# A graph layer's joined stage with three table buffers, single turned parts in halves, and its small work placed between the table products

### What does this kernel compute?

```python
N, E, H, HS, RT, NT, L = 6250, 100000, 8, 16, 32, 16, 2
# x [N, 128] float32; src, dst, edge types [E] (sorted by dst); node types [N]
def typed_linear(x, t, W):
    y_all = jnp.einsum('nd,tdo->nto', x, W)
    return jnp.take_along_axis(y_all, t[:, None, None], axis=1)[:, 0]

def edge_softmax(a, dst, n):
    amax = jax.ops.segment_max(a, dst, num_segments=n)
    ex = jnp.exp(a - amax[dst])
    s = jax.ops.segment_sum(ex, dst, num_segments=n)
    return ex / s[dst]

def gt_layer(x, ntype, etype, src, dst, Wk, Wq, Wv, Wa, Watt, Wmsg, pri, skip, g, b):
    n = x.shape[0]
    k = typed_linear(x, ntype, Wk).reshape(n, H, HS)
    q = typed_linear(x, ntype, Wq).reshape(n, H, HS)
    v = typed_linear(x, ntype, Wv).reshape(n, H, HS)
    kT = jnp.einsum('nhd,htdo->nhto', k, Watt)
    vT = jnp.einsum('nhd,htdo->nhto', v, Wmsg)
    kw = kT[src, :, etype]
    m = vT[src, :, etype]
    a = jnp.einsum('ehd,ehd->eh', kw, q[dst]) * pri[:, etype].T / SQRT_D
    att = edge_softmax(a, dst, n)
    msg = (m * att[:, :, None]).reshape(-1, H * HS)
    hag = jax.ops.segment_sum(msg, dst, num_segments=n)
    h = jax.nn.silu(typed_linear(hag, ntype, Wa))
    alpha = jax.nn.sigmoid(skip[ntype])[:, None]
    h = h * alpha + x * (1.0 - alpha)
    mu = jnp.mean(h, axis=-1, keepdims=True)
    var = jnp.mean((h - mu) ** 2, axis=-1, keepdims=True)
    return (h - mu) * jax.lax.rsqrt(var + 1e-05) * g + b
h = x
for l in range(L):
    h = gt_layer(h, ntype, etype, src, dst, Wk[l], Wq[l], Wv[l], Wa[l], Watt[l], Wmsg[l], pri[l], skip[l], ln_g[l], ln_b[l])
return h @ ff_w + ff_b
...
out = _layernorm(x + _L0_gnn_ref(x, ...), axis=-1)
```

### Which lines change?

The joined stage gets three stage buffers, which take the whole of the memory that the attention's row buffers use; before, two buffers took two thirds of it and the turned parts and relation weights the rest. The relation weights and spread parts move to the memory of the sums. To make room, the turned parts (x_spreadT) become single and are renewed in halves of eight heads, and the group buffers of the joined stage (g_inT, g_th, g_h, g_hnT) become single; the closing stage gets its own, double, buffers (o_...). The layer 2 relation weights are loaded after the aggregated rows are stored, not before. The 16 heads of a tile are built and copied in four parts, and the small work of each engine (turning, projecting, keeping q, k and v, gate, residual, norm) stands between the parts. The loop over turns becomes straight code. The computation is the same.

```diff
-LOOP_TURNS = 6
+STAGES = 3
...
-        stage = region_a[:, :].rearrange("p (r t n) -> p r t n", r=2, t=RT)
-        rb16 = region_b[:, :].bitcast(BF16)
+        stage = region[:, :].rearrange("p (r t n) -> p r t n", r=STAGES, t=RT)
...
-        kvq = spare[:, 0:KV_RING * 3 * D].rearrange("p (r n) -> p r n", r=KV_RING)
-        kv_left = spare[:, KV_RING * 3 * D:KV_RING * 3 * D + 4 * D].rearrange("p (r n) -> p r n", r=2)
         q_stage = spare[:, 0:NTILES * D].rearrange("p (c d) -> p c d", c=NTILES)
         rel_f = spare[:, 0:L * 1024].rearrange("p (l n) -> p l n", l=L)
         rel_r = spare[:, 2048:3072]
         rel_p = spare[:, 3072:6144].bitcast(BF16).rearrange("p (l k w n) -> p l k w n", l=L, k=2, w=3)
         rel_pri = spare[:, 6144:6208].rearrange("p (l t) -> p l t", l=L)
-        w_rel = rb16[:, 0:8192].rearrange("p (k n) -> p k n", k=2 * H)
-        x_spread = rb16[:, 8192:12288].rearrange("p (r k w d) -> p r k w d", r=2, k=2 * H, w=PARTS)
-        x_spreadT = rb16[:, 12288:16384].rearrange("p (r k n) -> p r k n", r=2, k=2 * H)
-
-        arena = sb("arena", [P, 6400], F32)
+        w_rel = spare[:, 0:4096].bitcast(BF16).rearrange("p (k n) -> p k n", k=2 * H)
+        x_spread = spare[:, 4096:6144].bitcast(BF16).rearrange("p (r k w d) -> p r k w d", r=2, k=2 * H, w=PARTS)
+        kv_left = spare[:, 6144:6144 + 4 * D].rearrange("p (r k d) -> p r k d", r=2, d=HS)
...
+        g_inT, o = take(arena, 0, GROUP * D, **group_of)
+        g_th, o = take(arena, o, GROUP * D, **group_of)
+        g_h, o = take(arena, o, GROUP * D, **group_of)
+        g_hnT, o = take(arena, o, GROUP * D, **group_of)
         g_hn, o = take(arena, o, 2 * GROUP * D, **pairs)
-        g_hnT, o = take(arena, o, 2 * GROUP * D, **pairs)
-        tile_is_type, o = take(arena, o, SORTED_TILES * NT, "p (i t) -> p i t", t=NT)
+        g_in, o = take(arena, o, 2 * GROUP * D, **pairs)
+        kvq, o = take(arena, o, KV_RING * 3 * D, "p (r n) -> p r n", r=KV_RING)
+        spread_words, o = take(arena, o, 2 * H * P // 2, "p n -> p n")
+        x_spreadT = spread_words.bitcast(BF16).rearrange("p (k n) -> p k n", k=2 * H)
+        g_res, o = take(wqf, NT * 4 * D, 2 * GROUP * D, **pairs)
+        o_in, o = take(region, 0, 2 * GROUP * D, **pairs)
+        o_res, o = take(region, o, 2 * GROUP * D, **pairs)
+        o_x, o = take(region, o, 2 * GROUP * D, **pairs)
+        o_out, o = take(region, o, 2 * GROUP * D, **pairs)
+        o_inT, o = take(region, o, 2 * GROUP * D, **pairs)
+        o_th, o = take(region, o, 2 * GROUP * D, **pairs)
+        o_h, o = take(region, o, 2 * GROUP * D, **pairs)
+        o_hn, o = take(region, o, 2 * GROUP * D, **pairs)
+        o_hnT, o = take(region, o, 2 * GROUP * D, **pairs)
...
+            def group(self, n):
+                return Tile((self.g + n) * GROUP)
+
+        def stage_free(l, tile):
+
+            return tile.n % STAGES, 16 * (tile.n // STAGES) + 16 * l * stage_uses(tile.n % STAGES)
+
+        def stage_uses(r):
+
+            return len(range(r, SORTED_TILES, STAGES))
+
+        STEPS = [Tile(n) for n in range(-4 * GROUP, SORTED_TILES)]
...
+                    load_res(g_res, x_sorted, 0)
+                    load_res(g_res, x_sorted, 1)
+                    sp.wait_ge(agg_stored, 16 * len(AGG_PARTS))
                     relation_weights(1)
-                    sp.wait_ge(agg_stored, 16 * len(AGG_PARTS))
-                    load_res(x_sorted, 0)
-                    load_res(x_sorted, 1)
...
-                for half in range(2):
-                    sp.wait_ge(spread_T[half], TILES * (l + 1))
+                sp.wait_ge(table_psum, 2 * H * TILES * (l + 1))
...
-                                            in_=stage[:, tile.par].rearrange("p t n -> p (t n)"), in_offset=None,
-                                            bounds_check=N - 1, oob_is_err=False).then_inc(table_stored[tile.par], 16)
-
-                for at in range(-4 * GROUP, SORTED_TILES + 1):
-                    tile = Tile(0, at)
+                                            in_=stage[:, tile.n % STAGES].rearrange("p t n -> p (t n)"), in_offset=None,
+                                            bounds_check=N - 1, oob_is_err=False).then_inc(table_stored[tile.n % STAGES], 16)
+
+                for tile in STEPS + [Tile(SORTED_TILES)]:
...
-                else:
-                    act.wait_ge(pad_rows_stored, 16)
-                    act.wait_ge(parts_stored, 16 * 6 * L)
-
-                def evict(tile):
-                    wait(act, table_stored[tile.par], 16 * tile.half + 16 * (TILES // 2) * l)
-                    for k in ACT_HEADS:
-                        act.wait_ge(table_psum, 2 * H * tile.n + (2 * H * l * TILES + k + 1))
-                        nc.scalar.copy(stage[:, tile.par, :, k * HS:(k + 1) * HS],
+
+                def evict(tile, heads):
+                    r, stored_ = stage_free(l, tile)
+                    wait(act, table_stored[r], stored_)
+                    for k in heads:
+                        act.wait_ge(table_psum, 2 * H * (l * TILES + tile.n) + k + 1)
+                        nc.scalar.copy(stage[:, r, :, k * HS:(k + 1) * HS],
                                        bank[TABLE_BANK + k % TABLE_BANKS][:, :].rearrange("p (t o) -> p t o", t=RT)).then_inc(stage_act, 1)
 
                 def turn_hn(tile):
 
-                    act.wait_ge(hnT_psum, tile.g + (l * GROUPS + 1))
-                    wait(act, qkv_psum, tile.n + (l * TILES - GROUP))
-                    nc.scalar.copy(g_hnT[:, tile.gpar], by_tile(bank[SPREAD_BANK[0]])).then_inc(hnT_ready, 1)
+                    act.wait_ge(hnT_psum, l * GROUPS + tile.g + 1)
+                    wait(act, qkv_psum, l * TILES + tile.n)
+                    nc.scalar.copy(g_hnT, by_tile(bank[SPREAD_BANK[1]])).then_inc(hnT_ready, 1)
 
                 def keep_qkv(tile):
 
-                    act.wait_ge(qkv_psum, tile.n + (l * TILES + 1))
-                    wait(act, spread_ready, tile.n + (l * TILES + 1 - KV_RING))
-                    wait(act, q_scattered[tile.k], 16 * (2 * tile.turn + tile.at // KV_RING) + 16 * (TILES // KV_RING) * l)
+                    act.wait_ge(qkv_psum, l * TILES + tile.n + 1)
                     for half in range(2):
-                        wait(act, spread_T[half], tile.n + (l * TILES - 1))
+                        wait(act, spread_T[half], l * TILES + tile.n - 1)
                     heads = bank[QKV_BANK][:, D:3 * D].rearrange("p (k d) -> p k d", d=HS)
                     nc.scalar.copy(x_spread[:, tile.par, :, 0:3, :], bc(heads, 2, 3)).then_inc(upper_ready, 1)
+                    wait(act, spread_ready, l * TILES + tile.n + 1 - KV_RING)
+                    wait(act, q_scattered[tile.k], 16 * (tile.n // KV_RING) + 16 * (TILES // KV_RING) * l)
                     nc.scalar.copy(kvq[:, tile.k], bank[QKV_BANK][:, 0:3 * D]).then_inc(kvq_ready, 1)
...
                 def step(tile):
 
-                    if l == 0 and tile.first and tile.at == 0:
+                    if l == 0 and tile.n == 0:
                         act.wait_ge(prep_done, 1)
-                    group = lambda n: tile.shift(n * GROUP - tile.j)
+                    coming = tile.group(2)
                     if tile.real:
-                        evict(tile)
-                    if tile.j == 1 and group(1).real:
-                        turn_hn(group(1))
+                        evict(tile, ACT_HEADS[0:2])
+                    if tile.j == 1 and tile.group(1).real:
+                        turn_hn(tile.group(1))
+                    if l and tile.j == 3 and tile.group(3).real:
+                        turn_in(tile.group(3))
+                    if l and tile.j == 0 and coming.real:
+                        gate(coming)
+                    if tile.real:
+                        evict(tile, ACT_HEADS[2:4])
+                    if l and tile.j in (1, 2) and coming.real:
+                        scale_res(0, g_res, coming.g, coming.gpar, coming.g // 2, (2 * tile.j - 2, 2 * tile.j - 1))
+                    if tile.real:
+                        evict(tile, ACT_HEADS[4:6])
                     if tile.shift(3).real:
                         keep_qkv(tile.shift(3))
-                    if not l:
-                        return
-                    if tile.j == 3 and group(3).real:
-                        turn_in(group(3))
-                    if tile.j == 0 and group(2).real:
-                        gate(group(2))
-                    if tile.j < 2 and group(2).real:
-                        scale_res(0, group(2).g, group(2).gpar, group(2).ghalf, (2 * tile.j, 2 * tile.j + 1))
-
-                in_turn(act, step)
+                    if tile.real:
+                        evict(tile, ACT_HEADS[6:])
+
+                for tile in STEPS:
+                    step(tile)
...
-                def build(tile):
-
-                    for k in range(2 * H):
-                        if k == 0:
```

(181 more changed lines are left out.)

104 lines of the change are left out of this document (42 added, 62 removed).

### What did one profiled run look like?

The page is one execution under the profiler, slowest core; times in us unless marked ns, Lnnn a source line. Parts: engine busy times, 40 slices in busy tenths (PEclk is TensorE's granted clock), DMA queues, the critical chain, the costliest instruction groups (busy, mean ns, idle before and its releaser), DMA issues.

```text
span 4026.6 us, 64104 instructions
## 1 busy us (share of the span) xinstructions
PE 2584.4 (64%) x14623; PEld 1783.1 (44%) x14624; DVE 2755.9 (68%) x6812; ACT 1745.2 (43%) x3923; POOL 2588.7 (64%) x2658
## 2 busy tenths in 40 slices
PE   0466676746677666666467667646666666666487
PEld 0122232325556555555233333325555555555365
DVE  5555555657777777777567766667777777777654
ACT  0266666633433334343366666643334343434332
POOL 3655555467777777775355555467777777777266
PEclk9988888856667777676688888867776767676555
DMA  3588888654444444545587898844444444444322
GB/s 79 160 341 353 356 363 366 281 154 138 134 135 136 134 138 136 137 135 136 123 362 311 355 371 350 369 130 133 134 135 135 136 136 138 132 139 124 79 72 54
DMA packets 304527, 778.12 MB, mean 193 GB/s; under 512 B 71221, under 2 KB 231973, under 8 KB 291721
## 3 DMA queue, kind: packets, MB, share of 16 engines
q0 software_dynamic: 112720, 651.93, 45.8%
q1 hardware_dynamic: 174093, 121.51, 11.6%
q10 hardware_dynamic: 17408, 1.08, 0.3%
HBM read 336.69 MB, written 569.46 MB: 225 GB/s over the span
## 4 chain that ended last, share of the span: by engine, by line
POOL 41%; DMA 22%; issue 16%; PE 12%; ACT 3%; DVE 3%; SPq 1%; DVEq 0%; POOLq 0%; ACTq 0%
POOL region L730 39%; DMA relation_table<-region,scatter_node 20%; PE bank L986 6%; ACT region L786 3%; POOL node_of_place L599 1%; SPq L459 1%; PE bank L1101 1%; PE bank L1100 1%; DMA region<-relation_table,key_of 1%; DVE sums L1598 1%; PE bank L1145 1%; PE bank L1099 1%; PE bank L1082 1%; POOL sums L612 0%; DVE region L1407 0%
## 5 line engine op out<-in xcount | busy, mean ns | idle before, releaser
L730 POOL DMA_INDIRECT region<-relation_table,key_of x1664 | 1632.2, 981 | 517.5 <-issue 503.9
L1145 PE MATMUL bank<-region,arena 128*128 128x136 f32 x3328 | 748.0, 392 | 425.6 <-DVE region L1583 336.2
L986 PE MATMUL bank<-region 128*128 128x512 bf16 x2048 | 679.9, 466 | 369.7 <-ACT region L786 353.1
L1145 PEld LDWEIGHTS bank<-region,arena 128*128 128x128 f32 x3328 | 637.0, 277 | 519.2 <-DVE sums L1598 278.6
L1407 DVE COPY region<-bank 128x512 f32<-128x512 f32 x896 | 582.7, 687 | 364.6 <-DMA relation_table<-region,scatter_node 283.0
L786 ACT COPY region<-bank 128x512 f32<-128x512 f32 x1152 | 637.8, 588 | 330.2 <-DMA relation_table<-region,scatter_node 231.6
L893 ACT ACTIVATE arena<-iota_free,minus_dst 128x128 f32<-128x128 f32 x1664 | 528.4, 388 | 537.1 <-PE bank L1145 532.0
L1131 PE MATMUL bank<-region_q,arena 128*128 x4992 | 579.4, 281 | 79.4 <-DVE arena L1569 74.6
L1561 DVE TENSOR_TENSOR region<-bank,region 128x512 f32<-128x512 f32 x416 | 287.4, 691 | 470.2 <-DMA region<-relation_table,key_of 451.9
L986 PEld LDWEIGHTS bank<-region 128*128 128x128 bf16 x2048 | 205.5, 102 | 840.5 <-ACT region L786 517.6
L1131 PEld LDWEIGHTS bank<-region_q,arena 128*128 128x128 bf16 x4992 | 506.7, 129 | 143.5 <-issue 90.9
(11 more groups left out here) (235 smaller groups left out, 2879.5 us busy)
## 6 DMA issues: line engine op xcount, KB each, us to landing
arena<-edge_places SPq DMA_DIRECT2D x416, 128.0 KB, 3.2
region<-relation_table,key_of POOLq DMA_INDIRECT x1664, 3.4
arena<-segment_flags SPq DMA_DIRECT2D x104, 128.0 KB, 3.1
sums<-q_rows SPq DMA_DIRECT2D x6, 768.0 KB, 7.8
aggregated_rows<-sums SPq DMA_DIRECT2D x6, 768.0 KB, 5.2
region<-relation_weight_parts SPq DMA_DIRECT2D x32, 128.0 KB, 8.6
x_sorted<-arena SPq DMA_DIRECT2D x16, 256.0 KB, 10.4
sums<-x_sorted SPq DMA_DIRECT2D x16, 256.0 KB, 11.6
```

What stands on the lines that cost most here:

```text
L730: pool.indirect_dma_start(out=rows[:, block_.r, q * QUAD + s], out_offset=None, in_=table, in_offset=bass.IndirectOffsetOnAxis(ap=key_of[: ...
L986: nc.tensor.matmul(bank[TABLE_BANK + k % TABLE_BANKS][:, :], x_spreadT[:, tile.par, k, :], w_rel[:, k, :], start=True, stop=True).then_inc ...
L1145: ins = nc.tensor.matmul(bank[SUM_BANK[q % 2][pair]][:, s * SUMC:(s + 1) * SUMC], onehots[:, at, 2 * pair + s], rows[:, block_.r, slot, RH ...
```

### How long did it take before?

| what | value |
|---|---|
| median of 3 runs | 4025.08 us (4021.05 to 4028.0) |
| the profiled execution's own time | 4028.41 us |
| its span | 4026.6 us |
| mean granted TensorE clock | 0.748 |
| busy: PE, DVE, ACT, POOL | 64%, 68%, 43%, 64% |
| first and last table scatter, layer 1 | 181.6 us, 810.5 us |
| first and last table scatter, layer 2 | 2002.7 us, 2646.6 us |
| DMA moved | 778.12 MB |

### What did the forecast say?

With the landing out of the refill loop, DMA rate and engine pace were to bound the joined stages. Gains of 73 and 61 us, less 14 us, gave 4025 - 120 = 3905 us, between 3840 and 3970 us.

### What happened to the run time?

Run time went down by 2.8%.

| | before | after |
|---|---|---|
| median of 8 runs | 4023.07 us (4018.72 to 4031.57) | 3911.16 us (3901.11 to 3917.39) |
| ratio, 95% interval | | 0.9719 (0.9705 to 0.9733) |
| span of the profiled execution | 4026.6 us | 3904.9 us |
| mean granted TensorE clock | 0.748 | 0.761 |
| first table scatter, layer 1 | 181.6 us | 196.4 us |

The spans are those of one profiled execution each, so they differ by 121.7 us where the medians differ by 111.9 us. By these marks the 121.7 us are: a later start +14.8, joined stage of layer 1 -65.6 (from first scatter to first gather, 636.1 to 570.5), the stretch from there to layer 2's first scatter +4.0, joined stage of layer 2 -63.5 (649.7 to 586.2), and everything after it -11.4.

What follows compares the result with a forecast made beforehand.

Steps and rivals of the forecast that it cites:

- 73 and 61 us: Joined stages: layer 1 falls to 563 us (73 us less), layer 2 to 589 us (61 us less).
- 14 us had been taken back: Allowance of 14 us for a lower clock and for weights loaded later at layer 2's start.
- the landing in the refill loop of every tile: Joined stages: a buffer is refilled only after its scatter lands, DMA then fed by one scatter; a third buffer removes this.
- tiles with few nodes: Joined stages: such tiles send little, and two buffers do not even this out; no size given.
- The DMA limit: Joined stage of layer 1: about 228 MB, which at 411 GB/s takes 555 us.
- 8.8 and 9.2 us a tile: Joined stages: engines' pace with small work between products, 8.8 in layer 1, 9.2 in layer 2, where DVE has the norm.
- strongest way to the other side: Joined stages: single buffers make engines wait, clock 0.5 gives 10.2 us a tile, ending at 4045 us; chance of slower 0.08.
- A lower clock for a denser PE: Joined stages: a denser PE sees a lower clock; part of the 14 us taken back.
- relation weights loaded later in layer 2: Layer 2's start: weights loaded later may cost a few microseconds; part of the 14 us taken back.
- the rest of the kernel as unchanged: Attention and closing stage: they stay as they are.

### Why was the prediction right, and what in it was wrong?

3905 us was predicted, between 3840 and 3970 us, and 3911.16 us was measured, 2.8% less than before (0.9719, 0.9705 to 0.9733). The sum holds in part because terms were right and in part by luck. In the two profiled executions the two joined stages, from the first table scatter to the attention's first gather, became 65.6 and 63.5 us shorter, 129 us together, where 73 and 61 us, 134 us together, were predicted. The starts of the two stages cost 18.8 us in all (14.8 and 4.0 us), where 14 us had been taken back, for other losses. These two misses, 10 us together, were met by an 11.4 us shorter rest that nobody predicted; so 121.7 us came of it in those two executions, and 111.9 us between the medians.

**The main cause: the third stage buffer.** With the changed kernel cut back to two stage buffers the time was 4196.29 us; with two buffers and each engine's small work put back behind the tile's products, 4048.62 us (1.0046 of before); with three buffers in that same order, 3885.01 us (0.9631). So in the old order of work the third buffer alone is worth 1.0046 - 0.9631 = 4.15%, 167 us, and the two joined stages show the same 167 us: 632.5 to 551.8 us and 644.8 to 558.7 us from first to last table scatter. It does so by keeping the DMA engines fed: their share between 300 and 700 us is 0.85 at 346 GB/s with two buffers in the old order (the columns are start:end, length, busy of PE, PEld, DVE, ACT, POOL, granted clock, DMA share, GB/s), and 0.99 at 406 GB/s with three:

```profile
300.00:700.00 400.00, 270.31 (x1365) 116.67 (x1366) 228.61 (x351) 242.78 (x438) 217.96 (x232) 0.85 0.85 346
```

**Where the DMA stood idle before.** The prediction gave two reasons: the landing in the refill loop of every tile, after which the DMA engines are fed by one scatter alone; and tiles with few nodes, which it mentioned last and gave no price. The traces put the loss on the second. DMA in 40 slices of 10 us between 300 and 700 us, in the kernel before:

```profile
DMA  9992999399939993999998399999969995999699
GB/s 369 428 383 120 400 424 396 125 427 410 419 141 374 433 394 145 383 429 407 426 426 346 96 433 433 404 403 421 424 265 420 428 406 180 419 402 406 225 413 369
```

The same with three buffers and the small work last:

```profile
DMA  9999999999999899998999999999999999999998
GB/s 427 415 395 397 418 389 394 395 419 408 424 406 398 359 404 411 421 406 363 382 399 395 420 421 405 427 421 404 425 391 418 405 416 411 421 410 419 424 423 346
```

And two windows of the kernel before:

```profile
330.00:340.00 10.00, 8.80 (x41) 3.55 (x41) 8.19 (x14) 8.31 (x16) 5.17 (x6) 0.83 0.30 120
340.00:370.00 30.00, 19.91 (x100) 8.68 (x99) 15.35 (x25) 16.64 (x31) 16.65 (x19) 0.83 0.99 406
```

Two buffers fed the DMA engines fully through a run of full tiles, 0.99 at 406 GB/s. The holes stand at 330, 370, 410, 450, 520, 590, 630 and 670 us, and the tiles that hold 5, 4, 20, 5, 1, 60, 31 and 37 nodes of 128 (the last tile of a type) were issued at 325, 367, 405, 445, 519, 589, 627 and 669 us: each hole follows one of them, in the same order, and no tile with 100 or more nodes has one. Such a tile's scatter is over almost at once, and the full tile behind it could not be filled before the full tile ahead of it had landed, since these two share a buffer; then hardly anything was in flight for the 6.8 to 7.5 us of its filling. At the first hole the scatter ahead landed at 316.48 + 13.09 = 329.57 us and the next full one was issued at 336.46 us, 6.9 us later:

```profile
316.48 13.09 DMA relation_table<-region,scatter_node
...
336.46 12.19 DMA relation_table<-region,scatter_node
```

Layer 2 of the kernel before shows the same, in slices of 10 us from 2060 to 2460 us; the tiles of 5, 5, 4, 20, 5, 1 and 60 nodes were issued there at 2109, 2149, 2192, 2234, 2275, 2347 and 2422 us:

```profile
DMA  9999929994799759994999399999919999999799
GB/s 412 370 423 385 440 78 419 401 401 156 315 376 371 295 223 375 422 382 191 401 425 365 129 393 430 399 354 423 438 50 422 401 434 405 412 391 395 290 383 385
```

With three buffers that tile has a buffer that came free one tile sooner, and the holes are gone. So the step that failed in this part is the landing in every tile's loop: through full tiles two buffers already kept the DMA engines full.

**The DMA limit was right.** It was worked out as 228 MB at the 411 GB/s of the best 20 us of the kernel before, 555 us a stage. With three buffers and the small work last, the stages took 559.2 and 566.1 us to the first gather, the marks of that sum (551.8 and 558.7 us to the last scatter), at 406 and 407 GB/s, and when each scatter of layer 2 carried half a row in that order, its stage fell to 515.4 us: the DMA rate is the bound there. The Trainium skill, Perfetto Trace Analysis, section Roofline, puts the practical ceiling of a single active trn2 core at the aggregate of its 16 DMA engines, about 435 GB/s, and not at its share of the memory's bandwidth, 358 GB/s; by that rule a rate above 358 GB/s is normal, and the trace agrees, with 407 GB/s at a share of 0.99.

**What failed: the small work between the products was taken as harmless.** The prediction used the 8.6 us a tile from the end of layer 1's stage, where the small work still stood last, and set 8.8 and 9.2 us a tile for the new order; the changed kernel took 563.0/63 = 8.9 and 578.8/63 = 9.2 us. The figures came out close, but not for the reason given (the norm on VectorE in layer 2): VectorE's norm work is the same in every kernel here, and with three buffers and the old order layer 2 took 558.7/63 = 8.9 us a tile, held by the DMA rate; with its scatters halved as well it took 515.4/63 = 8.2 us. What bounds layer 2 of the changed kernel is a round of two engines that wait for each other, each with its instructions in a fixed order. Halving its scatters left its stage at 574.6 us, with a DMA share of 0.55, so the DMA is not what it waits for. The chain of waits in layer 2's full stretch says the same: the table scatter held 65.6% of it before and 17.9% in the changed kernel, the products (L986 and L992) 19.2% and 32.4%. In layer 1 the scatter still held 36.9% of the changed kernel's chain (300 to 700 us), so both limits show there. The two chains of layer 2:

```profile
by line: DMA relation_table<-region,scatter_node 65.6%; PE bank L986 19.2%; ACT region L786 7.4%; issue 6.3%; PE bank L1007 0.7%; PE bank L1016 0.4%; DVE region L1407 0.3%; ACT sums L804 0.3%; ACTq L785 0.2%; ACT region L803 0.2%; DVE regio
...
by line: PE bank L992 32.4%; DMA relation_table<-region,scatter_node 17.9%; issue 10.0%; ACT region L789 8.6%; PE bank L1013 7.1%; PE bank L1022 6.2%; ACT arena L807 4.2%; DVE arena L1440 3.7%; DVE region L1417 3.1%; PE bank L1037 2.6%; PE 
```

The round is this. ScalarE keeps q, k and v of the tile three ahead (copies them out of their PSUM bank) before its last three copies of a tile; the keeping waits until PE has turned the last half of the next tile, at the end of PE's own tile; and PE can't go on until ScalarE's copies free the banks. The waits of the changed kernel between 300 and 700 us (us in total, times, longest) show both sides. With the keeping moved behind the copies ScalarE's wait (the second line) is not among the waits any more. PE's wait for ScalarE's copies is, at 112.0 us in 73 waits, but the copies themselves then wait for landed scatters, 65.5 us in all against 14.0 us in the changed kernel:

```profile
PE bank L992 <- ACT region L789: 99.7, 56, 2.5
...
ACT sums L804 <- PE bank L1013: 75.5, 43, 2.7
```

With only that move the kernel took 3883.97 us (0.9633), as fast as with all small work last. So the order of the change costs 0.9719 - 0.9631 = 0.9%, 35 us, with three buffers (0.6 to 1.2% by the intervals), and this one place in it is the whole of that cost as far as the runs can tell: both kernels end at the DMA rate, which would hide what the other places cost. With two buffers the order costs 1.0406 - 1.0046 = 3.6%, 145 us; that the filling is then part of the loop is argued, and no run with two buffers moved the keeping alone. The prediction's strongest way to the other side, single buffers that make engines wait on every part of a tile at a granted clock of 0.5, was thus half true: the waits are real, but the clock stayed at 0.80 or above in the full stretch of layer 1 in every kernel, the waits that cost time come from one misplaced piece, and the single buffers with two stage buffers in the old order left the stages as long as those of the kernel before, 632.5 and 644.8 against 628.9 and 643.9 us.

**The 14 us taken back were the right size for wrong reasons.** Two were given. A lower clock for a denser PE: the granted clock between 300 and 700 us was 0.85 before, with PE busy for 69%, and 0.88 after, at 74%, and no run here shows a loss by it. The other kernels do not show the forecast fall either: 0.80 at 61% busy (the changed kernel with two buffers), 0.85 at 68% (two buffers, small work last), 0.89 at 74% (three buffers, small work last), 0.96 at 80% (the same with layer 2's scatters halved, in layer 2), though 0.87 at 78% in layer 2 of the changed kernel with halved scatters. And relation weights loaded later in layer 2: from layer 1's last gather to layer 2's first scatter it took 119.7 us before and 119.3 us after, so they cost nothing. What did cost was not foreseen: GpSimd's first gathers now wait until the split relation weights are stored. The chain of the changed kernel shows it:

```profile
135.31 6.12 DMA relation_weight_parts<-sums
...
142.22 0.94 POOL arena L636
...
146.52 11.67 DMA arena<-in_x_dram,gather_node
```

Before, these gathers were issued from 136.3 us on and had landed at 145.0 us; now they are issued from 142.2 us on among other loads and land at 158.2 us, and the first table scatter comes 14.8 us later. With that wait moved to ScalarE, in the kernel with the small work last (and layer 2's scatters halved, which acts later), the first scatter came at 183.2 us and not at 194.2 us.

**The sum as measured, by the ratios of the runs:** +18.5 us for memory, straight code and waits (12 us of it the later start), -167 us for the third buffer, +35 us for the place of the small work: -113 us, against -120 us predicted. The split between the last two terms holds for this order of undoing them; in the changed order of work the third buffer is worth 1.0406 - 0.9719 = 6.9%. The prediction took the rest of the kernel as unchanged; in the two profiles the part behind layer 2's joined stage is 11.4 us shorter, and the stretch between layer 1's stage and layer 2's first scatter 4.0 us longer. Of the 11.4 us, 5.2 us lie in the attention of layer 2, whose gathers took 1071.5 us before and 1066.3 us after, and 6.2 us after it; the gathers of layer 1 moved the other way, 1065.3 to 1069.7 us. Over all the kernels here, whose attention issues the same gathers, these gathers of a layer took between 1065 and 1076 us, so differences of this size also come without a cause in the code. Why the part behind is 11.4 us shorter stays open.

### What carries over to other kernels?

Where transfers of uneven size leave a ring of buffers, look at the DMA rate in slices as long as one transfer, not at its mean: here 0.88 was 0.99 with a hole after each small transfer, and one more buffer closed the holes. Then look for the next limit by halving the transfer, not by busy shares: halving layer 2's scatters shortened its stage by only 4 us, so the changed kernel no longer waited for the DMA rate there, although its DMA share was 0.96. And when small work is placed between products, place each piece by what it waits for: one copy whose input is ready only at the end of the neighbour's tile, put before copies that the neighbour needs, cost as much as a fifth of what the third buffer gave.

### What did the runs show of the hardware that was not expected?

The granted TensorE clock in the joined stages was not lower where PE had less idle time, though a fall had been forecast: 0.80 with PE busy for 61%, 0.85 at 68%, 0.96 at 80%, and 0.87 at 78%. What grants it isn't settled by these runs. The mean of one product of 128x512 over the whole run was 466 ns before and 431 ns after, but it does not follow the clock from kernel to kernel: with two buffers it was 440 ns at a clock of 0.80, and with two buffers and the small work last 463 ns at 0.85. And the DMA's share of 0.96 in a stretch did not mean that the stretch was bound by it: with half the bytes to scatter the stage took 574.6 us instead of 578.8 us.
